# Per-channel extremes of a normalised activation: one pass in the weights' stage, or one per batch in the embedding loop

### Which function is being tuned?

```python
h = segm_table[segment_label] + pos[None, :, :] + token_table[input_tensor]
x = layernorm(h)                                   # (8, 1024, 192)
gmax = jnp.maximum(jnp.abs(x).max(axis=(0, 1)), 1e-08)     # per channel, over all tokens
wmax = jnp.maximum(jnp.abs(qkv_w).max(axis=0), 1e-08)
cs = 2.0 ** round_ln(gmax ** ALPHA / wmax ** (1.0 - ALPHA))
x_s = x / cs[None, None, :]
w_s = qkv_w * cs[None, :]
xq, _ = fq_act(x_s)        # needs the minimum and the maximum of all of x_s
wq = fq_weight(w_s)
```

### What does the change do?

Each batch of the embedding loop gets two more VectorE instructions, which reduce the batch's 1024 tokens of `xnT` to a maximum and a negated minimum per channel. Ahead of them VectorE waits until ScalarE has copied the last tile of the batch. The weights' stage reduces the eight values of each channel instead of all of `xnT`.

```diff
--- before.py
+++ after.py
@@ -128,6 +128,7 @@
         stX = ExitStack()
         sbX, _, _ = alloc(stX)
         xnT = sbX("xnT", [CH, 2, T], F32)
+        xext = sbX("xext", [CH, 2, 2, B], F32)
         with ExitStack() as st:
             sb0, ps0, sem0 = alloc(st)
             posb = sb0("posb", [P, TPB, C], F32)
@@ -233,7 +234,7 @@
                     for q in range(4):
                         w = slice(q * T // 4, (q + 1) * T // 4)
                         v.tensor_scalar(srow[:, w], srow[:, w], sel[:, 0:1], None, ALU.is_equal).then_inc(s_oh, 1)
-                    PER = 2 * HB + 2 * TPB + 2
+                    PER = 2 * HB + 2 * TPB + 4
                     first = ch.n
                     with v.Fori(0, B) as b:
                         ch = Chain(v, s_ch, b * PER + first)
@@ -264,7 +265,17 @@
                             v.wait_ge(s_tr, b * TPB + u + 1)
                             v.tensor_scalar(xn[:, p:p + 1, :], h0[:, ds(b * TPB + u, 1), :], mv[:, u, 0:1],
                                             rstd[:, u:u + 1], ALU.subtract, ALU.mult).then_inc(s_xn, 1)
-                    assert ch.n == PER, (ch.n, PER)
+
+                        v.wait_ge(s_ev, b * TPB + TPB + 2)
+                        v.sem_inc(s_seen, 1)
+                        rows = xnT[:, :, ds(b * N, N)]
+                        ch.go(v.tensor_reduce(xext[:, 0, :, ds(b, 1)].rearrange("p c a -> p (c a)"), rows, axis=AX.X,
+                                              op=ALU.max))
+                        ch.go(v.tensor_reduce(xext[:, 1, :, ds(b, 1)].rearrange("p c a -> p (c a)"), rows, axis=AX.X,
+                                              op=ALU.min, negate=True))
+                    ch = Chain(v, s_ch, B * PER + first)
+                    ch.join()
+                    assert ch.n == 0
 
                 @block.tensor
                 def _(pe):
@@ -355,8 +366,8 @@
                 def _(v):
                     ch = Chain(v, s_ch)
                     ch.link(v.memset(g2[:, :], -3e38))
-                    ch.link(v.tensor_reduce(cst[:, :, 0], xnT[:, :, :], axis=AX.X, op=ALU.max))
-                    ch.link(v.tensor_reduce(cst[:, :, 1], xnT[:, :, :], axis=AX.X, op=ALU.min, negate=True))
+                    ch.link(v.tensor_reduce(cst[:, :, 0], xext[:, 0, :, :], axis=AX.X, op=ALU.max))
+                    ch.link(v.tensor_reduce(cst[:, :, 1], xext[:, 1, :, :], axis=AX.X, op=ALU.max))
                     ch.link(v.tensor_tensor(cst[:, :, 2], cst[:, :, 0], cst[:, :, 1], ALU.max))
                     v.wait_ge(s_ld, 16)
                     ch.link(v.tensor_reduce(cst[:, :, 3], ws[:, :, :], axis=AX.X, op=ALU.max, apply_absolute_value=True))
```

### What did one profiled run look like?

One profiled execution on the slowest core, in us unless ns is written; L12 is line 12 of the kernel. 1 busy time (PEld: TensorE's weight loads), 2 busy tenths in 40 slices (PEclk: granted clock), 3 DMA queues, 4 the chain that ended last, 5 costly groups with the idle time before them and its releaser, 6 DMA issues. The chain is left out here.

```text
span 5325.3 us, 72768 instructions
## 1 busy us (share of the span) xinstructions
PE 4159.9 (78%) x17358; PEld 1681.6 (32%) x17359; DVE 4551.3 (85%) x9026; ACT 3508.9 (66%) x3635; POOL 758.0 (14%) x821
## 2 busy tenths in 40 slices
PE   3376788788688888888888888888888435799999
PEld 1122111111122222222222222222222115686678
DVE  6853999999899999999999999999999875535555
ACT  2155444444499999999999999999999422111111
POOL 4000222222100000000000000000000000530045
PEclk9975555555555555555555555555555555899999
DMA  3012000000033333333333333333333206222233
GB/s 55 6 30 44 7 7 7 7 7 7 5 78 78 75 79 76 76 79 75 78 79 75 78 78 75 78 77 77 78 75 78 45 0 188 73 64 77 77 97 99
DMA packets 914556, 324.95 MB, mean 61 GB/s; under 512 B 829110, under 2 KB 900960, under 8 KB 914208
## 3 DMA queue, kind: packets, MB, share of 16 engines
q1 hardware_dynamic: 893000, 283.40, 22.4%
q0 software_dynamic: 21504, 40.93, 3.1%
HBM read 61.52 MB, written 61.36 MB: 23 GB/s over the span
## 5 line engine op out<-in xcount | busy, mean ns | idle before, releaser
L974 PE MATMUL rem<-lev,ident 128*128 128x512 f16 x1536 | 952.2, 620 | 443.2 <-ACT sq L1022 442.5
L1078 DVE SCALAR_TENSOR_TENSOR ex<-sq,sc,pw 128x1024 f32<-128x1024 f32 x768 | 982.8, 1280 | 40.7 <-ACT sq L1022 21.2
L975 PE MATMUL rem<-halv,mident 128*128 128x512 f16 x1536 | 973.4, 634 | 0.0
L1040 ACT ACTIVATE ex<-ex,esum 128x1024 f32<-128x1024 f32 x768 | 876.7, 1142 | 0.0
L1022 ACT ACTIVATE sq<-rem,sc 128x1024 f32<-128x1024 f32 x768 | 847.6, 1104 | 8.1 <-PE rem L975 8.1
L1054 ACT ACTIVATE rat<-ex 128x2048 uint16<-128x2048 f32 x384 | 733.7, 1911 | 19.6
L985 PE MATMUL scp<-st 16*128 16x512 f16 x1536 | 723.1, 622 | 27.0 <-DMA st<-qk_scr 26.5
L713 ACT ACTIVATE dab<-sdf 128x1024 f32<-128x1024 f32 x384 | 393.2, 1024 | 511.6 <-PE sdf L691 511.6
L739 DVE CUSTOM_DVE_ANT_0 sums<-sps,dab 128x512 f32<-128x512 f32 x768 | 509.9, 716 | 20.1 <-ACT dab L713 20.1
L974 PEld LDWEIGHTS rem<-lev,ident 128*128 128x128 f16 x1536 | 195.6, 127 | 1039.2 <-ACT sq L1022 767.8
L1068 DVE TENSOR_SCALAR a<-scp,sc,nbst 128x1024 int16<-128x1024 f32 x384 | 513.8, 1338 | 5.5 <-PE scp L985 5.5
(11 more groups left out here) (273 smaller groups left out, 5645.1 us busy)
## 6 DMA issues: line engine op xcount, KB each, us to landing
xs_scr<-zero SPq DMA_DIRECT2D x17, 768.0 KB, 6.7
xr<-xs_scr SPq DMA_DIRECT2D x136, 96.0 KB, 2.0
ys_scr<-yo SPq DMA_DIRECT2D x136, 96.0 KB, 1.6
qk_scr<-qk SPq DMA_DIRECT2D x128, 48.0 KB, 1.7
st<-qk_scr SPq DMA_DIRECT2D x96, 64.0 KB, 2.0
st<-qk_scr POOLq DMA_DIRECT2D x96, 64.0 KB, 2.3
trb<-rmu SPq DMA_TRANSPOSE x384, 3.7
x_scr<-xT SPq DMA_DIRECT2D x16, 384.0 KB, 3.5
```

Source lines behind the costliest of these rows:

```text
L974: pe.matmul(rem[:, cs], ident16[:, :], lev[m % 2][:, t, cs], start=True, stop=False)
L975: ins = pe.matmul(rem[:, cs], mident[:, :], halv[m % 2][:, t, cs], start=False, stop=True)
L1040: act.activation(ex[m][:, t, :], ex[m][:, t, :], ACT.Ln, scale=esum[m][:, 1, t:t + 1]).then_inc(s_ln, 1)
L1078: v.scalar_tensor_tensor(out=ex[m][:, t, :], in0=sq[t][:, :], scalar=s(KAPPA), in1=pw2[m][:, t, :].bitcast(BF16), op0=ALU.add, op1=ALU.mul ...
```

### How long did it take before?

| | before |
|---|---|
| device time, median of three | 5329.33 us (5329.15 to 5329.56) |
| the profiled execution's own time | 5326.92 us |
| its span | 5325.3 us |
| VectorE (DVE) busy | 4551.3 us, 85% |
| TensorE (PE) busy | 4159.9 us, 78% |
| ScalarE (ACT) busy | 3508.9 us, 66% |
| GpSimd (POOL) busy | 758.0 us, 14% |
| L358 and L359, the two reductions over `xnT` | 17.2 us each, once |
| L265, normalising a tile | 383 ns, 64 times |
| L310, copying a transposed tile | 380 ns, 64 times |
| L201, gathering a tile's rows | 999 ns, 64 times |
| L362, the reduction over the weights | 2.3 us, once |

### What was expected?

VectorE was taken to pace the embedding loop and be alone on the path in the weights' stage; 46 us added less 30 us gained gives +16 us on 5329.3 us: 5345 us, range 5338 to 5352 us.

### Did it help?

About level: a run takes 0.3% more time than it did.

| | before | after |
|---|---|---|
| device time, median | 5329.15 us (5326.16 to 5330.0, 8 runs) | 5344.99 us (5341.91 to 5347.6, 8 runs) |
| ratio after/before, 95% interval | | 1.003 (1.0021 to 1.0039) |
| profiled execution: span | 5325.3 us | 5344.6 us |
| granted TensorE clock over the span | 0.602 | 0.602 |
| first add of the embedding loop starts | 22.74 us | 22.09 us |

The kernel is 15.8 us slower, 0.3%. The pair instruction, the first VectorE work behind the weights' stage, starts 15.1 us later, so the change has had its effect by then. (In the kernel before the weights' stage reaches to 216 us, a little beyond the first 200 us of the span.) Start times are of one trace each. The loop's first add starts 0.65 us earlier in the trace of after, so over the loop and the weights' stage together the kernel after takes 15.7 us more.

What follows compares the result with a forecast made beforehand.

Steps and rivals of the forecast that it cites:

- +46 us in the embedding loop: Embedding loop: two added reductions per batch, 36 us in eight batches, plus 10 us of new wait in seven.
- 30 us in the weights' stage: Weights' stage: removing the long reductions leaves 34 us, less about 4 us waiting for the weights' load.
- VectorE sets the loop's time: Embedding loop: VectorE is the pacer; a reduction adds 2.28 us, a pair about 4.5 us, eight batches 36 us.
- The wait for ScalarE's copies: Embedding loop: reductions wait for ScalarE's last copy, 1.4 us after the last normalising instruction; new in seven batches, 10 us.
- The long reductions give 34 us: Weights' stage: two long reductions, 34.5 us, replaced by two over 96x16 at some 0.2 us each; leaves 34 us.
- the load takes back about 4 us: Weights' stage: load lands at about 143.5 us, weights' reduction could start at 139.8 us; waits about 4 us.
- The way to no change: Loop and load: idle time absorbs part, batch costs 4.7 us instead of 5.9, load's wait 2 us: 5336 us; within 0.2% 17%.
- The later stages only shift: Stages behind the weights' stage: they do the same work and should only shift.

### Why was the prediction right?

The forecast was 5345 us, slower by 0.3%, as +46 us in the embedding loop less 30 us in the weights' stage. Measured were 5345.0 us and 15.8 us more than before.

**The main cause.** The change moves the two passes over the normalised rows from one place where VectorE sets the time to another, so the passes themselves bring nothing: eight pairs of short reductions take about 35 us, the two long ones gave back 34 us. What is new are two waits. In each batch VectorE idles 1.63 us, 1.43 us more than before, until ScalarE has copied the last tiles, 10 us in seven batches; and the weights' load, which the long reductions had covered, is waited for 4.3 us. With the loop's reductions issued one batch later, the kernel took 5336.0 us instead of 5345.0 us. With the load issued early too, the first VectorE instruction behind the weights' stage (called the pair instruction here) started at 214.9 us, against 216.3 us before and 231.4 us after the change: up to there the slowdown is gone. This kernel took 5332.3 us, against 5328.1 us before in the same set of runs; the 4.2 us that are left arise in later stages, and their cause is open.

**VectorE sets the loop's time, so an added reduction costs its full length.** Held. The forecast took 2.28 us for one from the reduction over the weights, which has the same shape, and about 4.5 us for a pair. The two measured 2.28 and 2.27 us, 4.40 us for the pair to the next add. Placed one batch later, where nothing is waited for, a pair added 4.37 us. The Trainium skill says in "VectorE: DVE Perf Modes", section "The perf-mode tier table (the rule you actually need)", that `tensor_reduce` has only its 1x mode. The trace agrees as far as size goes: 96x16384 took 17.22 us and 96x2048 took 2.28 us, so the difference is 1.04 ns for each further element of a partition, and eight short ones last 18.2 us against 17.2 us for the long one.

**The wait for ScalarE's copies is new in seven batches and costs 1.4 us in each.** Held, with two small terms that were left out and nearly cancel. The copies end 1.38 us after the last normalising instruction, as forecast; the reduction starts 0.25 us behind them, and the 0.20 us that VectorE idled there before are gone. That makes 1.43 us. The total per batch was forecast as 5.9 us and measured as 5.81 us (20.11 less 14.30). From its first add to the weights' stage the loop took 116.3 us before and 161.9 us after, 45.6 us more against the 46 us forecast. With the wait and the loop's reductions added and the long ones kept, the pair instruction came 45.1 us late.

**The long reductions give 34 us, of which the load takes back about 4 us.** Held. From the stage's first VectorE instruction to the pair instruction it was 77.3 us before and is 47.4 us now, 29.8 us less. The forecast had the load land at about 143.5 us in the kernel before; from issue to landing it took 5.1 us there, which is 144.1 us, so the wait was to be 4.3 us. It is 4.32 us, and it vanished when the same transfer was issued in the embedding stage. The Trainium skill's "DMA: Bandwidth & Descriptors", section "Rules for kernel authors", puts it as "Issue the DMA early, do compute, wait on its semaphore late". The early load shows this: 4.2 us at the pair instruction.

**The way to no change was that idle time between dependent instructions takes up a part of the reductions and the wait.** Almost none of it did. VectorE's idle time between its dependent adds and statistics is 6.3 and 4.3 us in both traces. Only the 0.2 us ahead of a batch's first add went, 1.4 us in seven batches, against the 1.2 us per batch that this way asked for. The wait added by itself cost 14.2 us of the kernel's time. The sum of this way was also off by one: eight batches at 4.7 us less 32 us are about 5.6 us, which gives 5335 us and not 5336 us.

**The later stages only shift.** Held in the median. The pair instruction is 15.1 us later and the kernel 15.8 us. The single profiled execution is 19.3 us longer in its span; its last 4 us arise behind the pair instruction. In the median of eight runs they are not there, so they are not laid to the change. With the reductions one batch later, though, the medians do show 4.1 us, and with the early load too 5.6 us, that arise behind the pair instruction: a few microseconds of the later stages' time are not explained by a mere shift.

### What carries over to other kernels?

Moving a pass from one place where an engine sets the time to another, on the same engine, gains nothing by itself. Look at what the pass was covering where it stood (here a load of 4.9 us) and what it must wait for where it goes (here copies of another engine, 1.6 us a batch). A consumer placed in the same iteration as its producer's last step pays the pipeline's drain each time; placed one iteration later, behind independent work, it does not (here only the last of eight waits was left).

### What did the runs show of the hardware?

- The price of the same wait depends on what stands behind it. With a loop's turn and a short add behind it, it cost 1.88 us a batch; with 2.3 us reductions behind it, 1.43 us. VectorE started 0.71 us after the copies' end in one case and 0.25 us in the other.
- The first batch of the loop written out, with constant addresses, took 13.63 and 13.65 us in two traces instead of 14.65 us.
- The same 256 products ran at a granted TensorE clock of 0.90 in one kernel's trace and 0.83 in another's, 87 against 91 us, behind the same TensorE work at other times. In a third trace they took 90 us at 0.91. Differences of 4 us in the whole kernel's time are therefore not to be read without the trace of the stage that was changed.
